# Head intermediates in PSUM, seven weight tiles split before the tile loop, ten half-width tiles per unit, first logits between the gate and up products

## What was changed

- The exponentials of both head units go to PSUM banks that the tile loop does not use yet (the gate and up banks for unit 0, the down banks for unit 1), and so do e1 x v and unit 0's denominators; ScalarE writes a further copy of the second exponential to SBUF for GpSimd. The decay row is made by ScalarE. Reciprocals and the new x of the head go by sequence and no longer by channel half.
- Unit 0's logits stand between the gate and up products of tile 0; turning its routing weights comes after tile 1. The first gate product waits for the first sequence's `h_hi`, which VectorE makes.
- Seven weight tiles (four before) are split ahead of the loop, all splits of the loop are on GpSimd (VectorE had six), and their places in the loop move.
- LEAD is 10 (9 before). Unit 1's first four tiles no longer spread their routing weights by matmul; they take them by DMA from `cw_rows`, as other tiles do.
- The slots of the next block's preparation are spread wider over the tiles of block 0, by the table BESIDE (block 0: first number; later blocks: second).

```diff
...
-EARLY = 4
-LEAD = 9
-RECIPS = 5
+EARLY = 7
+LEAD = 10
...
-SPREAD = {n: u for u in range(2) for n in range(FIRST[u], FIRST[u] + 4)}
-
-SPLITS = {4: 0, 5: 1, 6: 2, 7: 4, 8: 6, 9: 8, 10: 9, 11: 11, 12: 13, 13: 14, 14: 16, 15: 18, 16: 19, 17: 20, 18: 21,
-          19: 22, 20: 24, 21: 25}
-DVE_SPLITS = (10, 13, 15, 17, 19, 21)
+SPREADS = 4
+
+SPLITS = {7: 0, 8: 1, 9: 4, 10: 6, 11: 7, 12: 8, 13: 9, 14: 10, 15: 11, 16: 17, 17: 18, 18: 20, 19: 25, 20: 26, 21: 27}
 SPLIT_AT = {n: j for j, n in SPLITS.items()}
+
+BESIDE = {
+    "load_k": (2, 0), "load_v": (4, 0), "k_statistics": (9, 1), "k_normalise": (10, 2), "turn_k": (11, 4),
+    "new_sums": (12, 5), "load_x": (13, 6), "weigh_new": (13, 6), "denominator": (14, 7), "weigh": (15, 7),
+    "weighed_sums": (16, 8), "numerator": (19, 10), "quotient_0": (21, 11), "x1_0": (22, 12), "x1_1": (24, 13),
+    "turn_x1": (25, 14), "h_statistics": (26, 15), "h_normalise": (27, 16), "turn_h": (28, 17), "logits": (29, 18),
+    "route": (30, 19), "turn_cw": (31, 20),
+}
+
+INVERT = ({14: (0,), 15: (1,), 17: (2,), 18: (3,), 20: (4,), 21: (5,), 22: (6,), 23: (7,)},
+          {8: (0,), 9: (1, 2), 10: (3,), 11: (4, 5), 12: (6, 7)})
...
+def due(part, n):
+
+    u, which, slot = beside(n)
+    return u if u is not None and BESIDE[part][which] == slot else None
...
+        def head_e1(u, c):
+
+            return ps_gate[:, c, 0:TOK // 2] if u == 0 else ps_y[:, 0, c * (TOK // 2):(c + 1) * (TOK // 2)]
+
+        def head_e2(u, c):
+            return ps_up[:, c, 0:TOK // 2] if u == 0 else ps_y[:, 1, c * (TOK // 2):(c + 1) * (TOK // 2)]
+
+        def exps_of(u):
+
+            n = runs_of(u)
+            return ps_mix[:, 1, 0:n * EXPERTS].rearrange("p (n e) -> p n e", n=n)
...
-            return 16 * sum(len(owners(WORK[i][1])) for i in range(n % 2, n + 1, 2) if i not in SPREAD)
+            return 16 * sum(len(owners(WORK[i][1])) for i in range(n % 2, n + 1, 2) if i >= SPREADS)
...
+            sp.wait_ge(head_xk_in[1].sem, 16)
...
-                if n == LEAD + 1:
+                if n == LEAD:
                     store_cw(1)
-                if n not in SPREAD:
+                if n >= SPREADS:
...
             def by_h(n, dst, part):
                 b, j, t0, w = WORK[n]
                 u = unit_of(n)
+                if n == 0:
+                    pe.wait_ge(first_hi_ready.sem, 1)
                 for c in range(CC):
                     if u is not None:
                         pe.wait_ge(h_hi_ready.sem, h_hi_ready.at(u) if u < 2 else h_hi_ready.at(u, c + 1))
                     times_hi(dst, weights(j, part, c), h_hi[:, c, t0:t0 + w], c == 0)
+                if n == 0 and part == 0:
+                    logits(0)
                 for c in range(CC):
...
+                if n == 0:
+                    pe.wait_ge(sum_a.sem, sum_a.at(1))
...
-                if n == 0:
...
+                if n == 1:
                     turn_cw(0)
...
-                if n == LEAD - 4:
+                if n == LEAD - 5:
                     turn_x1(1)
+                if n == LEAD - 3:
+                    turn_h(1)
                 if n == LEAD - 2:
-                    turn_h(1)
+                    logits(1)
                 if n == LEAD - 1:
-                    logits(1)
-                if n == LEAD:
                     turn_cw(1)
-                    spread_cw(LEAD)
-                    spread_cw(LEAD + 1)
-                if n == LEAD + 2:
-                    pe.wait_ge(act_ready.sem, LEAD + 2)
-                    spread_cw(LEAD + 2)
-                    spread_cw(LEAD + 3)
-                u, slot = slot_of(n)
-                if u is not None:
-                    mix(u, slot)
+                if due("turn_k", n):
+                    turn_k(due("turn_k", n))
+                if due("turn_x1", n):
+                    turn_x1(due("turn_x1", n))
+                if due("turn_h", n):
+                    turn_h(due("turn_h", n))
+                if due("logits", n):
+                    logits(due("logits", n))
+                if due("turn_cw", n):
+                    turn_cw(due("turn_cw", n))
...
-            logits(0)
...
+            def head_exps(u):
+
                 t0, w = UNITS[u][1], UNITS[u][2]
                 act.wait_ge(k_turned.sem, k_turned.at(u))
                 for c in range(CC):
-                    nc.scalar.activation(chan(e1_h)[:, c, t0:t0 + w], ps_mix[:, c, t0:t0 + w], ACT.Exp,
+                    nc.scalar.activation(head_e1(u, c), ps_mix[:, c, t0:t0 + w], ACT.Exp,
                                          bias=minus_u[:, c:c + 1]).then_inc(e1_ready.sem, 1)
-                if u >= 2:
-                    act.wait_ge(cw_stored.sem, cw_stored.at(u - 1))
-                for c in range(CC):
-                    nc.scalar.activation(chan(e2_den)[:, c, t0:t0 + w], ps_mix[:, c, t0:t0 + w], ACT.Exp,
+                for c in range(CC):
+                    nc.scalar.activation(head_e2(u, c), ps_mix[:, c, t0:t0 + w], ACT.Exp,
                                          bias=u_min[:, c:c + 1]).then_inc(e2_ready.sem, 1)
+                for c in range(CC):
+                    nc.scalar.activation(half(e2_den, u, c), ps_mix[:, c, t0:t0 + w], ACT.Exp,
+                                         bias=u_min[:, c:c + 1]).then_inc(e2_copied.sem, 1)
...
                 nc.scalar.activation(ex[:, some, 0:EXPERTS], lsub[:, some, :], ACT.Exp).then_inc(ex_ready.sem, 1)
+                nc.scalar.activation(exps_of(u), lsub[:, some, :], ACT.Exp).then_inc(ex2_ready.sem, 1)
...
+            act.wait_ge(dve_const.sem, 1)
+            for c in range(CC):
+                part = decay[:, c * TOK:(c + 1) * TOK].rearrange("p (s t) -> p s t", t=STEPS)[:, :, 1:STEPS]
+                nc.scalar.activation(part, part, ACT.Identity, bias=decay_col[:, 1, c:c + 1]).then_inc(decay_ready.sem, 1)
             act.wait_ge(u_ready.sem, 2)
-            exps(0)
-            exps(1)
+            head_exps(0)
             split_w(0)
-            split_w(1)
-            head_first_steps(0)
-            split_w(2)
-            for i in range(runs_of(0)):
-                head_h(0, i, 1)
-            for i in range(runs_of(0)):
-                head_h_whole(0, i, 1)
-            split_w(3)
+            head_exps(1)
+            for j in range(1, STAGE + 1):
+                split_w(j)
+            head_h(0, 0, 1)
+            head_h_hi(0, 1, 1)
+            head_h(0, 1, 1)
+            split_w(STAGE + 1)
             routing_exp(0)
             silu(0)
+            split_w(STAGE + 2)
+            silu(1)
             keep_cw(0)
-            early_silu = 0
+            head_first_steps(1)
+            early_silu = 1
             for n in range(len(WORK)):
                 if n > early_silu:
                     silu(n)
                     early_silu = n
                 round_a(n)
...
                 nc.gpsimd.tensor_tensor(w_lo[:, j, :], w_raw[:, j % STAGE, :], w_hi[:, j, :].bitcast(F32),
-                                        ALU.subtract).then_inc(w_lo_pool.sem, 1)
+                                        ALU.subtract).then_inc(w_lo_ready.sem, 1)
...
-                if n in SPLIT_AT and SPLIT_AT[n] not in DVE_SPLITS:
+                if n in SPLIT_AT:
...
-
-            pool.wait_ge(sum_a.sem, sum_a.at(0))
             for c in range(CC):
                 head_weigh_new(0, c)
+            split_w(0)
             for c in range(CC):
                 head_numerator(0, c)
-            pool.wait_ge(sum_b.sem, sum_b.at(1, 1))
-            split_w(0)
-            inverse_deviation(0, h_eps, h_rs)
             split_w(1)
             split_w(2)
-            pool.wait_ge(cw_ready.sem, cw_ready.at(0))
-            split_w(3)
+            inverse_deviation(0, h_eps, h_rs)
+            for c in range(CC):
+                head_weigh_new(1, c)
+            for j in range(3, EARLY):
+                split_w(j)
+            for c in range(CC):
+                head_numerator(1, c)
...
-                nc.vector.tensor_tensor(cw[:, n0:n1, :], ex[:, n0:n1, 0:EXPERTS], rest[:, n0:n1, 0:EXPERTS],
+                dve.wait_ge(ex2_ready.sem, ex2_ready.at(u))
+                nc.vector.tensor_tensor(cw[:, n0:n1, :], exps_of(u), rest[:, n0:n1, 0:EXPERTS],
...
-                if n in SPREAD:
+                if n < SPREADS:
...
-                nc.vector.tensor_tensor(half(e1_h, u, c), half(e1_h, u, c), half(v_a, u, c),
-                                        ALU.mult).then_inc(ev_ready.sem, 1)
+                nc.vector.tensor_tensor(head_e1(u, c), head_e1(u, c), half(v_a, u, c), ALU.mult).then_inc(ev_ready.sem, 1)
...
+                head_sums(u, c, head_e1(u, c), sum_a)
+
+            def first_den(i, t0=0):
+
+                return ps_up[:, :, i * STEPS + t0:(i + 1) * STEPS]
+
+            def head_invert(u, i):
+                den = first_den(i, 1) if u == 0 else one_seq(den0, u, i, 1)
+                dve.wait_ge(den_ready.sem, den_ready.at(u))
```

(165 more changed lines are left out.)

237 lines of the change are left out of this document (83 added, 154 removed).

## The program it belongs to

```
k = layernorm(x)                                # 16 sequences x 128 steps x 256 channels
y = wkv(time_decay, time_first, k, v=ctx)       # per channel, over the 128 steps of a sequence:
    y_t = (e1*aa + e2*v_t) / (e1*bb + e2);  aa, bb = decayed aa, bb plus exp(k_t)*v_t, exp(k_t)
x = x + tanh(g_xattn) * y
h = layernorm(x)
cw = top 6 of softmax(h @ gate_w.T)             # 16 experts, other weights 0
x = x + tanh(g_ffn) * sum_e cw[:, e] * ((silu(h @ w_gate[e].T) * (h @ w_up[e].T)) @ w_down[e].T)
```

## Baseline

| what | value |
|---|---|
| time, median of 3 runs | 443.61 us (443.15 to 445.12) |
| the profiled execution | 445.42 us, span 443.6 us |
| TensorE matmul busy | 402.1 us, 91% of the span |
| VectorE, ScalarE, GpSimd busy | 254.3, 179.6, 191.5 us |
| mean granted TensorE clock | 0.979 |
| TensorE busy from 0 to 22 us | 3.29 us |
| TensorE busy from 230 to 330 us | 100.00 us |

### Its profile

One profiled execution on the slowest core, in us unless ns is written; L12 is line 12 of the kernel. 1 busy time (PEld: TensorE's weight loads), 2 busy tenths in 40 slices (PEclk: granted clock), 3 DMA queues, 4 the chain that ended last, 5 costly groups with the idle time before them and its releaser, 6 DMA issues.

```text
span 443.6 us, 5720 instructions
## 1 busy us (share of the span) xinstructions
PE 402.1 (91%) x1970; PEld 339.0 (76%) x1970; DVE 254.3 (57%) x480; ACT 179.6 (40%) x314; POOL 191.5 (43%) x144
## 2 busy tenths in 40 slices
PE   1189669789699999999999999999999999999996
PEld 1079659777578888888888888888888888888884
DVE  6876544469955454588753553799634433323332
ACT  3354254834235533733244526622345332233221
POOL 2549543596633323594332333754332332332232
PEclk9999699989979999999999999999999999999999
DMA  8143215553411135232211262312111241221221
GB/s 254 42 134 96 70 38 175 149 142 123 137 49 50 49 86 178 72 118 71 58 62 50 74 189 74 117 51 69 65 56 47 71 117 56 70 71 49 71 71 47
DMA packets 21836, 39.57 MB, mean 89 GB/s; under 512 B 3296, under 2 KB 5632, under 8 KB 21808
## 3 DMA queue, kind: packets, MB, share of 16 engines
q1 hardware_dynamic: 18784, 33.45, 23.6%
q10 hardware_dynamic: 3024, 5.77, 4.5%
HBM read 36.98 MB, written 2.23 MB: 88 GB/s over the span
## 4 chain that ended last, share of the span: by engine, by line
PE 71%; DVE 1%; DVEq 0%; issue 0%
PE ps_y L335 8%; PE ps_y L332 8%; PE ps_y L331 8%; PE ps_gate L331 8%; PE ps_gate L332 8%; PE ps_up L331 8%; PE ps_gate L335 8%; PE ps_up L332 8%; PE ps_up L335 7%; PE ps_mix L384 1%; PE ps_mix L365 1%; PE ps_mix L373 1%; PE ps_mix L352 0%; DVE num_y L881 0%; PE ps_mix L392 0%; DVE x_x L890 0%
## 5 line engine op out<-in xcount | busy, mean ns | idle before, releaser
L718 POOL TENSOR_TENSOR a_lo<-a,a_hi 128x512 fp32r<-128x512 f32 (+1 forms) x97 | 130.5, 1345 | 225.1 <-ACT a_hi L629 225.1
L953 DVE TENSOR_TENSOR ps_up<-a,ps_up 128x512 f32<-128x512 f32 (+1 forms) x89 | 59.1, 664 | 141.5 <-PE ps_up L335 111.3
L629 ACT CAST a_hi<-a 128x512 fp32r<-128x512 f32 (+1 forms) x97 | 56.4, 581 | 191.6 <-DVE a L956 177.4
L331 PE MATMUL ps_gate<-h_hi,w_hi 128*128 128x512 f32 (+1 forms) x194 | 74.5, 387 | 0.0
L331 PE MATMUL ps_up<-h_hi,w_hi 128*128 128x512 f32 (+1 forms) x194 | 72.6, 377 | 1.5 <-DVE a L956 1.5
L332 PE MATMUL ps_up<-h_hi,w_lo 128*128 128x512 f32 (+1 forms) x194 | 72.2, 376 | 0.0
L332 PE MATMUL ps_gate<-h_hi,w_lo 128*128 128x512 f32 (+1 forms) x194 | 72.1, 375 | 0.0
L331 PE MATMUL ps_y<-a_hi,w_hi 128*128 128x512 f32 (+1 forms) x194 | 71.6, 373 | 0.3 <-ACT a_hi L629 0.3
L332 PE MATMUL ps_y<-a_hi,w_lo 128*128 128x512 f32 (+1 forms) x194 | 71.4, 372 | 0.0
L618 ACT ACTIVATE a<-ps_gate 128x512 f32<-128x512 f32 (+1 forms) x97 | 54.1, 557 | 41.7 <-PE ps_gate L335 40.8
L956 DVE TENSOR_TENSOR a<-ps_up,cw_b 128x512 f32<-128x512 f32 (+1 forms) x89 | 58.8, 661 | 8.6 <-DMA cw_b<-cw_rows 5.7
(11 more groups left out here) (90 smaller groups left out, 386.0 us busy)
## 6 DMA issues: line engine op xcount, KB each, us to landing
w_raw<-w_all SPq DMA_DIRECT2D x22, 384.0 KB, 3.8
cw_b<-cw_rows SPq DMA_DIRECT2D x29, 256.0 KB, 3.1
cw_b<-cw_rows SPq DMA_DIRECT2D x14, 224.0 KB, 2.7
cw_b<-cw_rows SPq DMA_DIRECT2D x14, 192.0 KB, 2.8
cw_b<-cw_rows SPq DMA_DIRECT2D x15, 160.0 KB, 2.5
cw_b<-cw_rows SPq DMA_DIRECT2D x16, 128.0 KB, 2.8
out<-x_x SPq DMA_DIRECT2D x8, 256.0 KB, 3.7
cw_b<-cw_rows SPq DMA_DIRECT2D x17, 96.0 KB, 2.6
```

Of the source, the lines that this page charges most:

```text
L331: nc.tensor.matmul(dst, w[0], m_hi, start=start, stop=False)
L629: nc.scalar.copy(a_hi[:, n % 2, 0:w], a32[:, n % 2, 0:w]).then_inc(a_hi_ready.sem, 1)
L718: nc.gpsimd.tensor_tensor(a_lo[:, n % 2, 0:w], a32[:, n % 2, 0:w], a_hi[:, n % 2, 0:w].bitcast(F32), ALU.subtract).then_inc(a_lo_ready.sem, 1)
L953: nc.vector.tensor_tensor(up, a, up, ALU.mult).then_inc(gu_ready.sem, 1)
```

## Measured

Change in run time: -3.5%.

The changed kernel takes 427.75 us (four runs, 426.96 to 429.4) against 443.38 us beside it: a ratio of 0.9645, 95% interval 0.9604 to 0.9685, so 15.6 us less. The prediction was 430.7 us, range 423 to 440. The profiled executions took 445.42 us before and 427.13 us after; their spans differ by 18.3 us (443.6 and 425.3), more than the medians do, because the profiled execution of before was one of its longer ones.

A forecast was written before the change was run, and what follows sets the result against it. The prediction took TensorE to bound the kernel, with gains only in the gaps before 130 us. Its terms, 3 + 5.3 + 1 + 3 + 4 - 3.4 = 12.9 us, gave 430.7 us, range 423 to 440.

The forecast's parts named there:

- the term for block 1: Around the 4.1 us wait for block 1's x1: six weight splits leave VectorE, slots lie wider; 4 of 4.1 + 2.4 us.
- unit 1's spreading matmuls: In unit 1's first tiles: its 24 spreading matmuls on TensorE go, counted as 3 us gained.
- Unit 1's x1: TensorE's 4.4 us wait for unit 1's x1 and 1.9 us of slow clock go, less about 1 us: 5.3 us.
- The start: Ahead of the first expert product: logits moved, first scan sooner, x1's transposes needing one sequence; 3 us in all.
- the logits' move: At the start: unit 0's logits, 1.86 us ahead of the first gate product, move behind it; part of 3 us.
- a scan 0.7 us sooner: At the start: the first scan begins about 0.7 us sooner, as unit 1's normalisation no longer goes first.
- x1 by sequence: At the start: the transposes of x1 need only one sequence; part of the 3 us, no size of its own.
- Unit 1's normalisation: TensorE's next wait, 2.7 us for unit 1's normalisation, gains perhaps 1 us.
- rows that arrive late: A cost at unit 1's first tiles: their routing weights go through DRAM and may arrive late, 2 us.
- The way to a slower kernel: GpSimd, with every split and unit 0's inverse deviation behind two, holds up products: 447 us; chance of slower 0.07.

## Looking back

### Why the prediction was right in size and wrong in two of its terms

The forecast of 430.7 us was 3.0 us above the 427.75 us measured: of 15.6 us it named 12.9. Its frame held: TensorE had no gap from 130 to 330 us in either trace, and the whole gain came from gaps ahead of block 1. That the sum came so near is in part luck: the term for block 1 was 4.4 us too small, and the 3 us for unit 1's spreading matmuls, which the sum relied on, did not appear.

Where the 18.3 us between the two profiled executions lie (443.6 and 425.3 us of span), counted between the same points of work: 2.5 us in the start, 7.0 up to tile 8 (unit 1's x1 and normalisation), 0.4 up to the first full-width tile, 8.4 from there to block 1.

**The main cause, block 1.** The largest part lies in the last third of block 0. Between the same points of work (97.15 us before, 87.21 after) and block 1's first product (158.74 and 140.45) 8.4 us went: TensorE no longer waits 4.1 us for block 1's x1, which VectorE makes, and no slow clock follows. The prediction had the mechanism and gave it 4 of the 4.1 + 2.4 us of the wait and the slow clock behind it, so this term was mis-sized. Put back whole (six splits on VectorE, their old places, the steps packed into 21 tiles), it cost 12.4 us (440.2 against 427.75), and the 4.1 us wait for block 1's x1 came back. Piece by piece the splits on VectorE alone cost 1.6 us, the packed steps alone 3.4, both 5.9, and the old places of the splits on top 6.6. None of these pieces brought the wait back without the places; the places alone, or with only one of the other two, were not tried. The prediction thought of VectorE's busy time. What the runs showed is that the places decide whether a split stands ahead of x1, and that a split there costs more than its own length: a split on VectorE took 0.95 us with GpSimd nearly idle and 2.52 us beside a split of GpSimd, and the quotient ahead of x1 1.74 us in place of 0.62. The early load decides whether statistics that wait for data hold up a tile's product (in the packed kernel, 3.8 us for the load and 4.2 us of TensorE). In the trace of the kernel with all of block 1's treatment put back, the stretch from the full-width tiles to block 1 is 8.9 us longer than in the changed one, near the 8.4 us of the kernel before; the other 4.0 us lie in unit 1's tiles ahead of it, which took 38.78 us before and 38.38 after and so were no part of the gain. So 12.4 us is what the old treatment costs in the changed kernel, and 8.4 us what the change gained there.

**Unit 1's x1, the second cause: right.** The prediction expected the wait of 4.4 us and the slow clock behind it to go, for 5.3 us. From the first matmul with `h_lo` to tile 7 the kernel before needs 25.68 us and the one after 19.46, so 6.2 us went (4.5 us if one counts from the first product, which after the change has the logits behind it). The wait is gone and the clock, 0.53 from 48 to 53 us before, stays at 1.00 from 42 to 47 us. The PSUM places are not its cause: with the head in SBUF, the logits ahead of the loop and block 1's treatment put back there is still no such wait, and the way from the first product to tile 7 takes 20.64 us where the kernel before needs 26.68, with the logits ahead in both. What is left is the order that no experiment put back: GpSimd's share of unit 1 done before the loop and x1 one tile earlier on VectorE. How much each brings stays open.

**The start: near in size, with the main reason missing.** The prediction counted 3 us from the logits' move (1.86 us), a scan 0.7 us sooner and x1 by sequence. The first product came 4.3 us sooner (26.26 and 22.00), but 1.9 us of logits only moved behind it; at the first matmul with `h_lo` it is 2.5 us (27.26 and 24.74). It didn't speak of PSUM. With the head's exponentials, e1 x v and denominators in SBUF and every order kept, the first product fell back to 26.49 us and the time rose by 6.4 us. The two e1 x v of unit 1 took 2.38 us with both inputs in SBUF and 0.76 us with one input in PSUM, beside the same splits of GpSimd. For unit 0 one pair of VectorE's instructions went from 0.75 to 2.90 us and one instruction from 0.37 to 1.67, which is 3.5 of the 4.5 us by which the first product came later. This agrees with the Trainium skill, "SBUF — State Buffer", section "Who interferes with whom": a VectorE instruction with two SBUF inputs contends with a GpSimd instruction that reads SBUF, and one with at most one SBUF input, outside VectorE's 2-port modes, does not. The kernel before had avoided it at the start by keeping GpSimd's splits waiting until 18.76 us: its e1 x v of unit 0, with both inputs in SBUF and GpSimd idle, took 0.75 us. With the new order and the head in SBUF, the first matmul with `h_lo` came at 29.16 us, 1.9 us after the kernel before, so without the PSUM places the new order loses at the start. The logits' move is not shown to be worth its 1.86 us: beside a head in SBUF, with the logits (and block 1's old treatment) put back, that matmul came 1.4 us later, and tile 2 only 0.4 us.

**Unit 1's normalisation: right, small.** 1 us was said; the longest wait for it fell from 2.7 to 1.9 us.

**Unit 1's spreading matmuls: the step that failed.** The prediction took 3 us for the 24 matmuls that go, and charged 2 us for rows that arrive late. In the two traces the stretch from tile 8 to the full-width tiles gained 0.4 us in all. Put back in a kernel with packed steps, the 24 matmuls made it 3.4 us faster (427.73 against 431.12). There VectorE waited 2.75 us for rows that go through DRAM, the load of block 1's x went out behind that wait, and its late landing cost TensorE 4.2 us and the full clock. The failed step was to take work off the busiest engine as a gain without asking what its successor waits for: the 18 us around it hold 16.00 us of busy TensorE with the matmuls and 13.82 without. In the changed kernel that load is issued at 35.9 us, and TensorE waits only 0.3 us for a product with such rows. There the matmuls were not put back, since k's transposes take the PSUM bank of the spreads at tile 11, and whether their going is a gain or a loss stays open.

**The way to a slower kernel** was GpSimd, with all splits, holding up the products. It did not happen: TensorE waited 1.7 us for `a_lo` in all, 1.3 before.

**Do the parts add?** Not by themselves. With four things put back (the head in SBUF, block 1's splits and their places, its packed steps, the logits first) the kernel took 444.82 us, 1.0019 of the kernel before (1.0002 to 1.0035). That doesn't make the four the whole gain. The gain at unit 1's x1 stayed in that kernel: its tile 8 starts 5.0 us sooner than before, though its first product comes 3.3 us later. From tile 8 to the full-width tiles it then loses 5.9 us (44.64 us against 38.78), and block 1 starts level with the kernel before (158.82 and 158.74 us). Unit 1's rows through DRAM beside packed steps, a pair that neither the kernel before nor the changed one has, are the likely cause of that loss, of which putting back the 24 matmuls beside packed steps shows 3.4 us; the rest is not shown. Block 1 (12.4) and the head (6.4) alone come to 18.8 us and the four to 17.1, so at least 1.7 us is shared: a gap closed in one place opens in part in the next. What each part would bring in another order of putting back stays open.

### What to carry to other kernels

When two engines work beside each other, compare the time of one instruction with and without the other engine at work: three to four times the length (2.4 to 2.9 us for two where 0.76 is usual) can undo what a reordering saves, and an idle PSUM bank as the home of one operand removed it here. Fill-in work between tiles is placed by what stands behind it in the same engine's order: its data are loaded many tiles early, and movable work (splits) goes behind the last step that TensorE waits for. A few more matmuls on the busiest engine can cost less than data that come to it late. And a kernel that is as slow as the old one again has not thereby lost the same gains: compare the starts of the same work in both traces.

### What the runs showed of the hardware that was not expected

- The lengthening can hit either engine. Beside e1 x v at 2.90 us for two in place of 0.75 (about four times), GpSimd's split took 1.98 us in place of 1.81. Where VectorE's split of 2.52 us (0.95 with GpSimd nearly idle) began just behind a split of GpSimd, that split kept its 1.84 us, and GpSimd's next instruction, an `a_lo`, took 2.00 us in place of 1.30. These lengths fit engines that wait for each other's instruction: the rest of GpSimd's split (1.70 us from the start of VectorE's) and 0.95 us make 2.65, an estimate from the rows, near the 2.52 us.
- It depends on the operands, not on the engine being busy: two reciprocals, with one input, took 3.31 us with their operand in SBUF and 3.33 us in PSUM, both beside GpSimd's instructions. A scan with both inputs in SBUF took 0.68 us while GpSimd was idle, 0.98 us beside its product in the kernel with the head in SBUF and 1.53 us beside a split in the kernel before; with one input in PSUM it took 0.68 us beside GpSimd too. One pair with a single input doesn't fit: unit 0's two small first steps took 0.76 us in SBUF and 0.22 us written to PSUM, beside the same product of GpSimd; no run separates why.
- A load of 512 KB landed 6.3 us after its issue when it ran beside weight tiles and routing rows, and 5.1 us with fewer rows beside it.
